# A GNN layer's input weights multiplied into its attention weights on the chip, and the residual product moved into the edge phase

**Profiler page.** The page is one execution under the profiler, slowest core; times in us unless marked ns, Lnnn a source line. Parts: engine busy times, 40 slices in busy tenths (PEclk is TensorE's granted clock), DMA queues, the critical chain, the costliest instruction groups (busy, mean ns, idle before and its releaser), DMA issues.

```text
span 6498.1 us, 123151 instructions
## 1 busy us (share of the span) xinstructions
PE 5495.6 (85%) x28978; PEld 4358.3 (67%) x28978; DVE 4855.5 (75%) x12212; ACT 3177.7 (49%) x9443; POOL 3995.7 (61%) x4217
## 2 busy tenths in 40 slices
PE   8978888888889888889999997888888888888830
PEld 4556666666666666668888886666767666666620
DVE  4479999999999999955555554666666666666678
ACT  3445555555555555423333335555555555555510
POOL 1157777777777777623333336777777777777720
PEclk9989999999999999989999998888888888888875
DMA  5689999999999999821221114665656666666655
GB/s 172 212 245 298 298 296 298 296 298 296 298 295 298 296 298 296 275 79 59 59 60 60 59 58 127 161 162 158 165 160 161 162 161 161 161 161 160 161 148 156
DMA packets 1048515, 1254.69 MB, mean 193 GB/s; under 512 B 386654, under 2 KB 866226, under 8 KB 1047986
## 3 DMA queue, kind: packets, MB, share of 16 engines
q0 software_dynamic: 225280, 713.91, 37.9%
q1 hardware_dynamic: 569266, 297.01, 16.3%
q10 hardware_dynamic: 253440, 238.01, 10.6%
HBM read 918.97 MB, written 329.37 MB: 192 GB/s over the span
## 4 chain that ended last, share of the span: by engine, by line
PE 38%; DVE 36%; issue 14%; DMA 5%; POOL 3%; ACT 3%; SPq 1%; DVEq 0%; POOLq 0%; ACTq 0%
PE bank L670 32%; DVE sred L978 8%; DVE prod L972 6%; PE bank L673 5%; DVE ev L1062 5%; DVE acc L1077 5%; DMA Gf<-ft_tab,ef 4%; POOL Gf L464 3%; ACT xy L502 1%; DVE accr L1053 1%; DVE U L1020 1%; DVE Y L1021 1%; DVE arep L965 1%; ACT wlf L502 1%; DVE scan L1008 1%
## 5 line engine op out<-in xcount | busy, mean ns | idle before, releaser
L670 PE MATMUL bank<-ev,oh 128*128 128x264 f32 x7040 | 2089.5, 423 | 323.9 <-DVE ev L1062 323.6
L464 POOL DMA_INDIRECT Gf<-kv_tab,ef x1760 | 1787.1, 1015 | 626.9 <-issue 422.4
L464 POOL DMA_INDIRECT Gf<-ft_tab,ef x1760 | 1760.4, 1000 | 545.1 <-issue 484.4
L670 PEld LDWEIGHTS bank<-ev,oh 128*128 128x128 f32 x7040 | 1343.9, 203 | 544.3 <-DVE ev L1062 367.5
L670 PE MATMUL bank<-qs,oht 128*128 128x256 f32 (+1 forms) x7040 | 1470.3, 325 | 219.2 <-DVE prod L972 187.9
L670 PEld LDWEIGHTS bank<-qs,oht 128*128 128x128 f32 x7040 | 1145.7, 203 | 507.3 <-issue 413.8
L670 PE MATMUL bank<-Gf 128*128 128x128 f32 (+3 forms) x7056 | 1281.9, 336 | 3.4 <-ACT Gf L502 2.0
L1062 DVE TENSOR_TENSOR ev<-Gf,ex 128x528 f32<-128x528 f32 x1760 | 1232.6, 700 | 1.5 <-ACT ex L581 1.5
L502 ACT ACTIVATE oht<-bank 128x512 f32<-128x512 f32 x880 | 522.3, 594 | 1429.9 <-PE bank L673 1427.3
L670 PEld LDWEIGHTS bank<-Gf 128*128 128x128 f32 x7056 | 1037.9, 192 | 174.5 <-issue 98.5
L531 ACT ACTIVATE absd<-lane,ef 128x128 f32<-128x128 f32 x3520 | 1114.2, 391 | 13.5 <-DVE ef L934 13.5
(11 more groups left out here) (117 smaller groups left out, 4501.5 us busy)
## 6 DMA issues: line engine op xcount, KB each, us to landing
sums<-acc ACTq DMA_DIRECT2D x1760, 132.0 KB
qs<-q_tab SPq DMA_DIRECT2D x880, 128.0 KB
Gf<-kv_tab,ef POOLq DMA_INDIRECT x1760, 4.8
Gf<-ft_tab,ef POOLq DMA_INDIRECT x1760
Gf<-sums SPq DMA_DIRECT2D x196, 132.0 KB, 2.1
kv_tab<-Gf SPq DMA_DIRECT2D x98, 260.0 KB, 2.1
Gf<-in_x SPq DMA_DIRECT2D x196, 128.0 KB, 2.2
ef<-in_edges SPq DMA_DIRECT2D x880, 4.0 KB
```

Source lines behind the costliest of these rows:

```text
L464: pool.indirect_dma_start(out=rows[layer][B.slot][:, c, :], out_offset=None, in_=tab, in_offset=bass.IndirectOffsetOnAxis(ap=ef[:, B.n, c, ...
L670: return nc.tensor.matmul(o, a, r, start=first, stop=end)
```

**Timings so far.**

- profiled execution: 6499.97 us, span of its instructions 6498.1 us
- granted TensorE clock, mean: 0.924 of 2.4 GHz
- PE busy: 5495.6 us, 85%
- DVE busy: 4855.5 us, 75%
- POOL busy: 3995.7 us, 61%
- ACT busy: 3177.7 us, 49%
- q0 (gathers): 713.91 MB, 37.9% of 16 DMA engines' span
- HBM read, written: 918.97 MB, 329.37 MB

**Task.**

```python
h = relu(layernorm(x))
# layer 0: attention over edges, projection, layer norm, FFN (256 -> 1024 -> 256), layer norm
x = x + L0(h, edge_weight1, src, dst, ...)
h = relu(layernorm(x))
# layer 1
h = h @ W_lin + b_lin                      # h_in
feat = (h @ W_gat).reshape(N, 8, 32)
el = sum(feat * attn_l, -1); er = sum(feat * attn_r, -1)
e = leaky_relu(el[src] + er[dst], 0.2)
a = softmax of e over the edges of one dst
out = leaky_relu(segment_sum(feat[src] * a, dst) + gat_bias, 0.01)
x = x + h_in + out
```

**Change tried.** W_lge = W_lin (W_gat with its attention columns) and v_lge = b_lin (the same) are formed on the chip once, between turns 0 and 1 of the node stage. In a turn TensorE then multiplies h2T of tile t-3 by W_lge directly, where the W_lin product stood. The W_lin product, ScalarE's L660, the hl transposes and xh leave the node stage. VectorE writes `fo` and `ero` itself, adding v_lge (ScalarE's three copies go). GpSimd adds b_lin to xm. SP stores h2T and this xmb in two new tables instead of the one store of xh. In blocks 0 to 97 of the second edge phase SP loads both again, TensorE multiplies h2T by W_lin (now in the buffer of `steps`, free by then), VectorE adds xmb, and SP stores `xh_tab`. gat_bias is loaded with the other weights.

```diff
 SP, node stage
-                    sp.wait_ge(S_["m_dve3"], u + 1)
-                    sp.dma_start(xh_tab[bass.ds(u * P, P), :], xh).then_inc(S_["m_sxh"], 16)
-                    sp.wait_ge(S_["m_fo"], 3 * u + 3)
+                    sp.wait_ge(S_["m_cp2"], u + 1)
+                    sp.dma_start(h2t_tab[bass.ds(u * P, P), :], h2T).then_inc(S_["m_sh2"], 16)
+                    sp.wait_ge(S_["m_xmb"], u + 1)
+                    sp.dma_start(xm_tab[bass.ds(u * P, P), :], xmb).then_inc(S_["m_sxm"], 16)
+                    sp.wait_ge(S_["m_fo"], 2 * u + 2)
 SP, second edge phase
+            def lin_load(n):
+                wait(sp, S_["l_mm"], n - 1)
+                sp.dma_start(lin_h[:, n % 2, :], h2t_tab[bass.ds(n * P, P), :]).then_inc(S_[f"l_ld{n % 2}"], 16)
+                wait(sp, S_["l_st"], 16 * (n - 1))
+                sp.dma_start(lin_x[:, n % 2, :], xm_tab[bass.ds(n * P, P), :]).then_inc(S_[f"l_ld{n % 2}"], 16)
+            def lin_store(n):
+                sp.wait_ge(S_["l_made"], n + 1)
+                sp.dma_start(xh_tab[bass.ds(n * P, P), :], lin_x[:, n % 2, :]).then_inc(S_["l_st"], 16)
...
                         q_rows(layer, B, s, tile(B, s))
+                        if layer == 1 and s == 2 and 1 <= b <= NT:
+                            lin_store(b - 1)
+                        if layer == 1 and s == 5 and 1 <= b < NT - 1:
+                            lin_load(b + 1)
 GpSimd
+                if on(3, t):
+                    pool.wait_ge(S_["m_dve2"], M2 * (t - 3) + 5)
+                    wait(pool, S_["m_sxm"], 16 * (t - 3))
+                    pool.tensor_tensor(xmb, xm, v_blr, ALU.add).then_inc(S_["m_xmb"], 1)
 ScalarE
-                    copy(hv(fo[:, 0:HV])[:, :, 0:HD], hv(bank[7][:, 0:D]), S_["m_fo"])
-                    copy(fo[:, HV:FTW], bank[7][:, D:D + H], S_["m_fo"])
-                    copy(ero, bank[7][:, D + H:D + 2 * H], S_["m_fo"])
...
+                    wait(act, S_["m_sh2"], 16 * u)
                     act.activation(h2T, bank[5][:, 0:D], ACT.Relu).then_inc(S_["m_cp2"], 1)
-                    act.wait_ge(S_["m_mm2"], u + 1)
-                    for c in range(2):
-                        act.activation(hlT[:, c * P:(c + 1) * P], bank[6][:, c * P:(c + 1) * P], ACT.Identity,
-                                       bias=v_bl[:, c:c + 1]).then_inc(S_["m_cp3"], 1)
 TensorE, node stage
-                if on(4, t):
-                    u = t - 4
-                    pe.wait_ge(S_["m_cp3"], 2 * u + 2)
-                    turned(5, D, hlT, S_["m_tr3"])
-                    wait(pe, S_["m_fo"], 3 * u)
-                    product(bank[7][:, 0:D + 2 * H], hlT, w_ge, S_["m_mm3"])
...
                 if on(3, t):
                     pe.wait_ge(S_["m_cp2"], t - 2)
-                    for k in range(2):
-                        for c in range(2):
-                            m = mm(bank[6][:, k * P:(k + 1) * P], w_l[:, c, k * P:(k + 1) * P],
-                                   h2T[:, c * P:(c + 1) * P], c == 0, c == 1)
-                    m.then_inc(S_["m_mm2"], 1)
+                    pe.wait_ge(S_["f_w"], 3)
+                    wait(pe, S_["m_fo"], 2 * (t - 3))
+                    product(bank[7][:, 0:D + 2 * H], h2T, w_lge, S_["m_mm2"])
+                if isinstance(t, int) and t == 0:
+                    folded(product)
+            def folded(product):
+                for j in range(2):
+                    for i in range(2):
+                        m = tr(bank[6][:, (2 * j + i) * P:(2 * j + i + 1) * P], w_l[:, i, j * P:(j + 1) * P])
+                m.then_inc(S_["f_tr"], 1)
+                pe.wait_ge(S_["f_cp"], 3)
+                pe.wait_ge(S_["m_wge"], 1)
+                for i, b in ((0, 5), (1, 7)):
+                    for j in range(2):
+                        mm(bank[b][:, 0:D + 2 * H], w_lt[:, (2 * j + i) * P:(2 * j + i + 1) * P], w_ge[:, j, :],
+                           j == 0, j == 1)
+                product(bank[3][:, 0:D + 2 * H], blr, w_ge, S_["f_mm"])
 TensorE, second edge phase: after the sums of step 3, ahead of the rescale product
+            def linear(B):
+                pe.wait_ge(S_[f"l_ld{B.par}"], 32 * (B.half + 1))
+                if B.n:
+                    pe.wait_ge(E_["sadd"], 2 * B.n - 1)
+                for c in range(2):
+                    m = mm(bank[3 - B.par][:, P:P + D], lin_h[:, B.par, c * P:(c + 1) * P], w_l[:, c, :], c == 0, c == 1)
+                m.then_inc(S_["l_mm"], 1)
 ... and the spreading of a block's first step, which writes the same bank, waits for the addition
+                    wait(pe, S_["l_made"], min(B.n, NT))
 VectorE, second edge phase: in step 5, ahead of the weighing
+            def linear(B):
+                dve.wait_ge(S_["l_mm"], B.n + 1)
+                V.tensor_tensor(lin_x[:, B.par, :], bank[3 - B.par][:, P:P + D], lin_x[:, B.par, :],
+                                ALU.add).then_inc(S_["l_made"], 1)
 VectorE, node stage
-                    dve.wait_ge(S_["m_tr3"], t - 3)
-                    wait(dve, S_["m_sxh"], 16 * (t - 4))
-                    V.tensor_tensor(xh, bank[5][:, D:2 * D], xm, ALU.add).then_inc(S_["m_dve3"], 1)
+                    dve.wait_ge(S_["m_mm2"], t - 3)
+                    wait(dve, S_["m_sft"], 32 * (t - 4))
+                    V.tensor_tensor(hv(fo[:, 0:HV])[:, :, 0:HD], hv(bank[7][:, 0:D]), hv(v_lge[:, 0:D]),
+                                    ALU.add).then_inc(S_["m_fo"], 1)
+                    V.tensor_tensor(foe[:, HV:FTW + H], bank[7][:, D:D + 2 * H], v_lge[:, D:D + 2 * H],
+                                    ALU.add).then_inc(S_["m_fo"], 1)
```

More of the change, by code:

```diff
@@ L232, in build @@
         w_2 = carve(FC * D).rearrange("p (k n) -> p k n", k=FC)
-        w_l = carve(2 * D).rearrange("p (k n) -> p k n", k=2)
+        w_lge = carve(2 * (D + 2 * H)).rearrange("p (k n) -> p k n", k=2)
+        w_lt, blr, v_lge = carve(4 * P), carve(2 * P), carve(D + 2 * H)
         w_ge = carve(2 * (D + 2 * H)).rearrange("p (k n) -> p k n", k=2)
-        v_bp, v_g1, v_b1n, v_g2, v_b2n, v_b2, v_al, v_ar = [carve(D) for _ in range(8)]
+        v_bp, v_g1, v_b1n, v_g2, v_b2n, v_b2, v_al, v_ar, v_blr = [carve(D) for _ in range(9)]
         v_b1, v_bl = carve(FC), carve(2)
@@ L239, in build @@
         y, y2, h1, h1T, gT = carve(D), carve(D), carve(D), carve(D), carve(FFN)
-        z, z2, xm, h2, h2T, hlT, xh = [carve(D) for _ in range(7)]
-        fo, ero, wtmp = carve(FTW), carve(H), carve(D)
+        z, z2, xm, h2, h2T, xmb = [carve(D) for _ in range(6)]
+        foe, wtmp = carve(FTW + H), carve(D)
+        fo, ero = foe[:, 0:FTW], foe[:, FTW:FTW + H]
         used[0] = 0
-        v_gb = carve(D)
+        w_l = steps[:, 0:2 * D].rearrange("p (k n) -> p k n", k=2)
+        v_gb = steps[:, 2 * D:3 * D]
+        lin_h, lin_x = prod[:, 0, :, :], prod[:, 1, :, :]
         fin_in, fin_xh = [[carve(w) for _ in range(4)] for w in (HV, D)]
@@ L387, in _ @@
             m_turns(sp, m_turn)
-            sp.wait_ge(S_["m_sxh"], 16 * NT)
+            sp.wait_ge(S_["m_sxm"], 16 * NT)
+            sp.wait_ge(S_["m_sh2"], 16 * NT)
             sp.wait_ge(S_["m_sft"], 32 * NT)
+            for n in range(2):
+                lin_load(n)
             edge_phase(1)
-            sp.dma_start(v_gb, gb.partition_broadcast(P)).then_inc(S_["m_w"], 16)
+            sp.wait_ge(S_["l_st"], 16 * NT)
             def f_load(t, k):
@@ L785, in turn @@
                             columns(A)
+                        if s == 3 and layer == 1 and B.n < NT:
+                            linear(B)
                         if s == 2 and A.live:
@@ L1094, in turn @@
                             rescaled(A)
+                        if s == 5 and layer == 1 and B.n < NT:
+                            linear(B)
                         if V_.live:
@@ L1143, in _, with attention @@
             c1.seq(V.memset(fo[:, 0:HV], 1.0))
-            for c in range(2):
-                for k, v in enumerate((v_al, v_ar)):
-                    c1.seq(V.tensor_tensor(wtmp, w_ge[:, c, 0:D], v, ALU.mult))
-                    c1.seq(V.tensor_reduce(w_ge[:, c, D + k * H:D + (k + 1) * H], hv(wtmp), AXX, ALU.add))
-            dve.sem_inc(S_["m_wge"], 1)
+            def attention():
+                for c in range(2):
+                    for k, v in enumerate((v_al, v_ar)):
+                        c1.seq(V.tensor_tensor(wtmp, w_ge[:, c, 0:D], v, ALU.mult))
+                        c1.seq(V.tensor_reduce(w_ge[:, c, D + k * H:D + (k + 1) * H], hv(wtmp), AXX, ALU.add))
+                dve.sem_inc(S_["m_wge"], 1)
             def stats(ch, k, src):
@@ L1216, in m_turn @@
                     c1_.end()
+                if isinstance(t, int) and t == 0:
+                    attention()
             m_turns(dve, m_turn)
```

40 lines of the change are left out of this document (24 added, 16 removed).

**Forecast.** TensorE and its waits for ScalarE bound the node stage, gathers the second edge phase. Node stage -112.4, edge phase +1, final stage -0.4 make -111.8 us from 6499.97: 6388, median 6389; range 6368 to 6426.

**Outcome.** The edit saved 1.8% of the run time.

The changed kernel took 6388.54 us, the median of eight runs (6379.75 to 6392.8), beside 6501.83 (6499.25 to 6506.07) for eight runs of the kernel before on the same chips. The ratio is 0.9824, with a 95% interval from 0.9813 to 0.9834: 1.8% faster. The profiled execution took 6387.56, its span 6385.6. The forecast was 6389, so the total came out to within 1 us; its terms did not.

The account below looks back on a forecast made before the run.

Parts of the forecast that it names:

- Start of the node stage: Node stage's first turns: W1 starts some 5 us later but runs at full clock; +2 us, from -3 to +6.
- Steady turn: Node stage, per tile: W_lin and hl pair go, W1 waits for h1T's copy; 11.30 to 10.15 us, 94 x 1.15 = 108.
- rival B: Node stage: W1's new stall is mostly hidden, turn 9.8 us, total 6356 us; chance 6%.
- Tail: Node stage's end, behind the last h2T: W_lin, L660 and hl pair go, perhaps W_gat's lower clock; 3 us less.
- VectorE's cover: Node stage: VectorE's chain takes 9.70 us, 10.07 by the lock rule, so it stays under TensorE's turn of 10.15.
- rival A: Node stage: VectorE's chain or a longer stall sets the turn, up to 10.5 us; total 6420 us; chance 17%.
- Second edge phase: Added product, addition and transfers hide behind the gathers, which set the pace; +1 us, from 0 to 28.
- Below nothing: no gather is removed: Second edge phase: the step ruling out any gain there, since all 1,760 gathers remain.
- The delays in the block: Second edge phase: VectorE's rescale wait grows from 0.65 to 1.7 us per block; its rows wait falls from 335 to about 200.
- Rival C: Second edge phase: cold blocks' backlog outruns the ring, 39 us over some 15 cold stretches; total 6428 us; chance 9%.
- D: Second edge phase: product, delayed rescale and addition lie on every block's own chain; 6575 or 6538 us, slower; chance 5%.
- Final stretch: Forecast -0.4 us: the bias load leaves SP's queue at the final stage's start; the rest is untouched.

Follow-up runs that it names:

- The second experiment: The changed kernel with the h1 pair and ScalarE's copy of h1T moved behind Wp, ahead of the W_gat product: 6314.32 us, ratio 0.9709.
- the seventh experiment: The changed kernel with the second edge phase's linear product done seven times per block: 6526.33 us, ratio 1.0041.
- the first or fourth experiment: Against the changed kernel: first, the second edge phase's linear product, addition and transfers left out, 6401.07 us; fourth, that product done three times per block, 6409.88 us.

**Why the prediction was right and wrong.**

**Start of the node stage**: right. W1 starts at 2811.55 instead of 2808.11, while the first edge phase, which the change does not touch, ended 0.9 earlier (TensorE's last product there ends at 2774.66, before at 2775.58): 4.4 later counted from there, where some 5 were forecast. It is at full clock, 3.84 where it took 6.16 at the lower one, so it ends 2.0 later, forecast +2.

**Steady turn**: the mechanism held, and the chain shows the stall with the pieces forecast (0.69 from the end of the piece before, against 0.20 + 0.04 + 0.39 + 0.04 = 0.67). The mis-sized term is W_gat: Wp with W_gat takes 1.82 against 0.87 + 0.88. With 0.02 more in the stall and rounding that makes 10.24 instead of 10.15. It comes from the way the piece of 4.49 was split. I gave a 128-wide record 0.113, the value from the W_lin product, and so W_gat 0.88; after, the 1.82 less Wp's 0.87 leaves 0.95 for W_gat and 4.49 - 0.95 = 3.54 for W1. W1 behind its wait came out as forecast, 3.84 against 3.61 + 0.22, only because two errors in it cancel: less in stream, and 0.30 for the first work behind the wait instead of the transposed pair's 0.22. Unrounded the turn went from 11.295 to 10.240, by 1.055 instead of 1.15; over 94 turns 8.9 us are missing, most of the 10 that the stage gave less. The stall was not hidden, so rival B did not come.

**Tail**: of the 4 us in the tail (3 behind the last h2T, 1 for its wait) 2.0 came; from the last z to the first gather 14.8 became 12.8. I had allowed for W_gat to come off the lower clock; in the timeline of after, it did not:

```profile
3816.98 2.18 PE L703 MATMUL bank<-Gf 128*128 128x272 f32 x4 [0.47 <-ACT Gf L681]
```

That is 2.18 for 4 records, against 0.95 in the steady turn. A further 0.8 was lost between the last store into `ft_tab` and the first gather (3922.89 to 3925.67 before, 3819.79 to 3823.34 after), for a reason not followed up, and the last h2's wait gave 0.6 of its 1.0.

**VectorE's cover**: right in what decides. z still waits for TensorE, rival A did not come. The addition into fo starts 2.20 behind z, not 2.05, and xm's scaling 2.62 instead of 2.70. GpSimd's added addition (L520; it is the fourth, not the third as the prediction has it) stands beside a lengthened VectorE operation: the 128x8 one (L1234) takes 0.50 where the earlier trace rows has 0.17 for the like of it, and ends with the addition, at 3512.98 against 3512.95. VectorE's own chain is 10.24 - 0.46 = 9.78, with waiting for W_gat in it, where 9.70 stood; the 10.07 that the rule of the Trainium skill would have given was not reached. The second experiment shows that VectorE can keep up with a turn of 9.47, 0.77 under the change's 10.24.

**Second edge phase**: wrong, and the failed step is "Below nothing: no gather is removed". I took the row count of gathers as what fixes their time, though the earlier trace rows already had a median of 946 ns beside the 999 that I worked out from the earlier trace rows: over 90 us of disturbance in the stage. The other direction was open as well: with no product or three products the phase would have been 8 or 9 us longer than before. So +1 with bounds from 0 to 28 should have had bounds on both sides. I had looked for the cause in the load of DMA and VectorE; the exponentials in PSUM, with a DMA share of 0.69 against 0.68 from 4200 to 5900, took the excess from 82.3 to 11.2. The change also moved another operation with two SBUF inputs against the gathers, the rescaling of the running sums (L1105): the 87 gathers that start in it or in the addition after it are 6.4 us too long, where there were nearly none before. That it falls later because it waits longer for its product is my reading; with three products, where that wait is twice as long, only 3 gathers start in it.

The Trainium skill (SBUF — State Buffer, "Who interferes with whom") says that a VectorE instruction with two SBUF inputs contends with a GpSimd instruction that reads SBUF, while one with at most one SBUF input, outside the two-port performance modes, does not. The gathers are issued by GpSimd with their indices in SBUF, so by that rule they contend with a weighing of two SBUF inputs, and the runs agree: a mean of 993 ns with two inputs in SBUF, 952 with one. The same section tells of a probe in which this kind of operation did not stall a DMA; here the gather as GpSimd's trace has it does get longer (1.33 against 0.95), and the measurement decides. In the prediction I weighed this rule for GpSimd's additions and did not ask it of 1,760 gathers.

**The delays in the block**: right in kind. Rescale wait 1.47 for 1.7. Rows wait 263.2 for about 200; where the difference went was not followed up. Rival C did not come, nor did D; the seventh experiment shows D's mechanism with its signs, at a load the change stays far from.

**The clock**: from 4200 to 5900 the granted clock is 0.87 before, and 0.85, 0.91, 0.96 and 1.00 with no product, one, three and seven; below 1.00 these are mixtures of 1.2 and 2.4 GHz over time. The line of the seventh experiment:

```profile
4200.00:5900.00 1700.00, 1609.60 (x9236) 1343.79 (x9236) 1009.26 (x2554) 888.59 (x2552) 1196.60 (x1213) 1.00 0.63 167
```

The Trainium skill (TensorE: Matmul & The Clock Gate, "The HAM clock gate") has the clock rise under load and fall with idling; the trace agrees, 0.85 to 1.00 as the product is repeated. If the levels are 1.00 and 0.5, 0.87 means 26% of the time at the lower one and 0.91 means 18%, so the time at the lower clock shrank and is not gone. Two blocks of the kernel after, one at 0.55 with 73 records done, one at 1.00 with 99:

```profile
4072.43:4093.19 20.76, 20.41 (x73) 15.50 (x72) 9.01 (x23) 7.31 (x21) 15.88 (x17) 0.55 0.53 139
...
4300.80:4321.56 20.76, 16.30 (x99) 13.46 (x99) 13.76 (x36) 11.84 (x34) 15.82 (x17) 1.00 0.73 194
```

**Final stretch**: +2.8 instead of -0.4. Two profiles of the change have 279.9 and 279.4, so the spread between two executions, 0.5 here, does not account for it. Of the 2.8, 1.9 lie in the end of the edge phase: TensorE's last product ends 30.3 behind the last gather's start where it ended 28.4 behind. The reason was not followed up.

Taken together, the total came out to within 1 us by luck: +10 in the node stage and -14 in the gathers nearly cancel, with +3 at the end. Had the collisions gone the other way, as in the first or fourth experiment, the same node stage would have given some 6410, still inside the range.

**What stays open.** Why one product leads to fewer gathers starting in a weighing (368 and 356 in two profiles) than none or three (450, 518) is not derived. That the product shifts the weighings against the gathers is the reading that fits; no run moved a weighing by itself. That such a start costs time when both inputs are in SBUF, and none with one in PSUM, is shown. A version with two exponential buffers in PSUM was not tried.

**What to carry to other kernels.**

Where GpSimd's gathers set the pace, compare the median and the mean of their length before costing anything beside them: the difference times their count is time that can come or go with any edit that shifts VectorE's operations. Put one operand of the overlapping VectorE operation in PSUM; it was worth 76 us here, as much as moving the h1 pair. To read how much slack an engine has that follows another, add up all its waits for that engine in the turn, not only the one at its head.

**What the runs showed of the hardware.**

- A gather takes 0.946 us, and up to 1.50 when it starts in the course of a VectorE multiplication of 0.70 us with both inputs in SBUF. With one input in PSUM, 483 gathers that start so lose 0.5 us together; the longest gather of that run, 1.21, starts in another operation with two SBUF inputs.
- A 128x8 VectorE operation takes 0.50 beside a GpSimd addition of 128x256 (after), 0.17 without (before).
- The first float32 product behind a wait pays 0.30 us here (3.84 against 3.54 for 32 records), a transposed pair 0.22.
